# Two output banks for the expert items, a moved piece of the shared FFN, and five smaller moves

**Trace summary.** One profiled execution on the slowest core, in us unless ns is written; L12 is line 12 of the kernel. 1 busy time (PEld: TensorE's weight loads), 2 busy tenths in 40 slices (PEclk: granted clock), 3 DMA queues, 4 the chain that ended last, 5 costly groups with the idle time before them and its releaser, 6 DMA issues.

```text
span 332.0 us, 5195 instructions
## 1 busy us (share of the span) xinstructions
PE 251.5 (76%) x1310; PEld 192.4 (58%) x1311; DVE 170.2 (51%) x767; ACT 121.6 (37%) x321; POOL 124.0 (37%) x133
## 2 busy tenths in 40 slices
PE   6898868695968596596878887778587869588950
PEld 2466756574756484365755565656376558356950
DVE  4788866484656637243334444344333425233386
ACT  1786665544425111310234444343334425241210
POOL 1000074653727273563004552444443443653000
PEclk9999998876769587958979999898977969879995
DMA  8999711101101010133402322322322222102945
GB/s 262 435 170 285 255 55 34 48 32 35 40 24 48 17 59 24 48 102 95 109 19 67 88 80 75 80 64 64 79 56 65 72 64 56 55 32 81 393 142 177
DMA packets 26803, 33.05 MB, mean 100 GB/s; under 512 B 4493, under 2 KB 21008, under 8 KB 26656
## 3 DMA queue, kind: packets, MB, share of 16 engines
q1 hardware_dynamic: 20048, 21.69, 22.4%
q0 software_dynamic: 4128, 8.46, 7.7%
q10 hardware_dynamic: 2608, 2.68, 2.4%
HBM read 15.74 MB, written 12.75 MB: 86 GB/s over the span
## 4 chain that ended last, share of the span: by engine, by line
PE 43%; DVE 26%; issue 14%; another core or an unknown queue 11%; ACT 3%; DMA 1%; DVEq 1%; POOLq 0%
PE pKVN L1072 9%; PE pQ L1064 5%; PE pZ L1064 5%; PE pKV L883 4%; PE pN L873 4%; DVE ZB L527 2%; PE pKVN L873 2%; PE pKVN L923 2%; DVE X L836 2%; PE pT L1055 2%; DVE c_stat L487 2%; DVE top_i L581 1%; PE pN L1058 1%; DMA bo_row<-bo 1%
## 5 line engine op out<-in xcount | busy, mean ns | idle before, releaser
L333 POOL DMA_INDIRECT routed<-ZB,ROWS x64 | 61.6, 963 | 89.0 <-DVE ROWS L623 71.9
L343 POOL DMA_INDIRECT results<-Y x64 | 61.4, 960 | 88.9 <-DVE Y L729 66.7
L724 DVE SCALAR_TENSOR_TENSOR Y<-pKVN,XS,Y 128x128 f32 x80 | 28.1, 351 | 76.8 <-PE pKVN L1072 48.1
L1072 PE MATMUL pKVN<-WF,attT 128*128 x160 | 39.1, 329 | 18.5 <-DVE Y L724 9.8
L1072 PEld LDWEIGHTS pKVN<-WF,attT 128*128 128x128 f32 x160 | 28.6, 209 | 41.7 <-issue 39.3
L1064 PE MATMUL pQ<-WF,attT 128*128 x80 | 27.9, 434 | 2.0 <-ACT attT L434 1.7
L434 ACT COPY attT<-pT 128x256 f32<-128x256 f32 (+1 forms) x42 | 15.2, 362 | 35.9 <-PE pT L1058 19.7
L1064 PE MATMUL pZ<-WF,attT 128*128 x80 | 27.4, 427 | 1.3 <-issue 1.3
L883 PE MATMUL pKV<-WF,eq 128*128 128x128 f32 x128 | 20.0, 303 | 7.4 <-DVE X L740 7.4
L434 ACT COPY attT<-pN 128x256 f32<-128x256 f32 (+1 forms) x41 | 15.1, 368 | 27.3 <-PE pN L1058 11.8
L883 PEld LDWEIGHTS pKV<-WF,eq 128*128 128x128 f32 x128 | 18.2, 212 | 9.3 <-DVE eq L734 8.9
(11 more groups left out here) (159 smaller groups left out, 509.6 us busy)
## 6 DMA issues: line engine op xcount, KB each, us to landing
XS<-routed SPq DMA_DIRECT2D x80, 65.0 KB, 1.8
Y<-pad SPq DMA_DIRECT2D x1, 4160.0 KB
ZB<-results SPq DMA_DIRECT2D x8, 512.0 KB, 8.2
WF<-w_ffn SPq DMA_DIRECT2D x1, 3456.0 KB, 13.9
routed<-pad SPq DMA_DIRECT2D x33, 65.0 KB, 13.2
X<-x SPq DMA_DIRECT2D x8, 256.0 KB, 5.5
out<-X ACTq DMA_DIRECT2D x8, 256.0 KB, 2.1
routed<-ZB,ROWS POOLq DMA_INDIRECT x64
```

The lines of the kernel that those rows point to most:

```text
L333: nc.gpsimd.indirect_dma_start(routed, bass.IndirectOffsetOnAxis(ap=ROWS[:, q, t, k:k + 1], axis=0), Z[:, q, t, k, :], None).then_inc(scat ...
L343: nc.gpsimd.indirect_dma_start(results, bass.IndirectOffsetOnAxis(ap=Y[:, b * YROW + D:b * YROW + D + 1].bitcast(U32), axis=0), Y[:, b * Y ...
L724: nc.vector.scalar_tensor_tensor(part, pY, XS[:, j, D + 1:D + 2], part, ALU.mult, ALU.add).then_inc(s_y, 1)
L1072: nc.tensor.matmul(pY, xhT[:, (j + 3) % 2, 1, :], WF[:, 2 * EXP_DIM:][:, bass.ds(w, D)], start=True, stop=True).then_inc(s_D, 1)
```

**Starting point.**

- median of 3 runs: 337.36 us (332.27 to 339.33)
- profiled execution: 334.01 us, span 332.0 us
- mean granted TensorE clock: 0.863
- busy: TensorE products, VectorE, ScalarE, GpSimd: 251.5, 170.2, 121.6, 124.0 us
- attention and routing: about 0 to 142 us
- table, pads, early halves: about 142 to 168 us
- item loop: 168.7 to 301.4 us
- late halves, final sums, output: 301.4 to 332.0 us
- chain that ended last: PE 43%, DVE 26%, issue 14%, another core or an unknown queue 11%

**Task.**

```python
def _L0_attn_ref(x, wq, wk, wv, wo, bo):
    h = NUM_HEADS                      # 16 heads of 8
    q, k, v = (_split_heads(x @ w.T, h) for w in (wq, wk, wv))
    qf, kf = jax.nn.elu(q) + 1.0, jax.nn.elu(k) + 1.0
    denom = jnp.sum(qf * jnp.sum(kf, axis=-2)[:, :, None, :], axis=-1, keepdims=True) + EPS
    out = jnp.einsum('bhsd,bhde->bhse', qf, jnp.einsum('bhsd,bhse->bhde', kf, v)) / denom
    ...
    return out @ wo.T + bo

def _L0_ffn_ref(x, router_w, gate_up_w, down_w, shared_gate_w, shared_up_w, shared_down_w):
    logits = jnp.einsum('btc,ec->bte', x, router_w)
    top_vals, top_idx = jax.lax.top_k(logits, TOP_K)     # 2 of 16 experts
    gates = jax.nn.sigmoid(top_vals)
    ...                                                  # w_full: gate of each token and expert
    gate, up = jnp.split(jnp.einsum('nc,ech->neh', xf, gate_up_w), 2, axis=-1)
    out_all = jnp.einsum('neh,ehc->nec', jax.nn.silu(gate) * up, down_w)
    moe = jnp.einsum('ne,nec->nc', w_full, out_all)
    sg, su = (jnp.einsum('btc,sc->bts', x, w) for w in (shared_gate_w, shared_up_w))
    shared = jnp.einsum('bts,cs->btc', jax.nn.silu(sg) * su, shared_down_w)
    return moe + shared

x = x + _L0_attn_ref(_layernorm(x), ...)     # x: 16 sequences x 256 tokens x 128, float32
x = x + _L0_ffn_ref(_layernorm(x), ...)      # expert width 128, shared width 256
```

**Modification.** Seven things are changed. Items write their output alternately to two banks (`pY[0]`, `pY[1]`), so a down product waits for the item before last. The four gate and up parts of a turn's piece are issued together, before the turn's register loads, into one bank (`piece`). Six halves instead of seven are early, so eight are late. Six of the 16 pad DMAs go to ScalarE's queue. Filling products (`hold`: ones times ones, result unused) are added around the table and, behind a wait for the last early sum, before the item loop. The bias row is loaded by SyncE behind the third group of x, and its splitting moves behind the first statistics and into step 0. In the tail the final sums of the groups (`total`) are spread otherwise over the late halves, and the late halves wait for the last item's sum.

```diff
--- before.py
+++ after.py
@@ -33,13 +33,14 @@
 ITEMS = TURNS * BODY
 HALF = 2 * P
 HALVES = TOKENS // HALF
-AHEAD = 7
+AHEAD = 6
 PIECES = TURNS - 1
 AFTER = AHEAD + PIECES // 2
 WLEAD, YLEAD = 4, 5
 SPAN = 144
 PARTS = 3
 PAD_ROWS = 8
+ACT_PADS = 6
 YROW = D + 2
 T_ROW, T_EXP, T_Y = 0, 1, 2
 LAST = [b for b in range(BLOCKS) if b < 4 or b >= BLOCKS - 4 or (not 16 <= b < 52 and b % 2 == 1) or b % 4 == 3]
@@ -194,11 +195,12 @@
 
         pXH = [pT[:, 0:2 * P].rearrange("p (a c) -> p a c", a=2), pN[:, 2, :].rearrange("p (a c) -> p a c", a=2)]
         pGU = [pQ, pZ]
-        pY = pKVN[:, 0, 0:D]
+        pY = [pKVN[:, 0, 0:D], pN[:, 0, 0:D]]
 
         flat = lambda banks: banks.rearrange("p a c -> p (a c)")
         early = [(flat(pKVN[:, 2:4, :]), pT[:, :]), (pQ[:, :], flat(pKVN[:, 0:2, :])),
                  (flat(pN[:, 2:4, :]), flat(pN[:, 0:2, :]))]
+        piece = (pKVN[:, 2, :], pKVN[:, 3, :])
         late = [(flat(pKVN[:, 2:4, :]), flat(pN[:, 0:2, :])), (pQ[:, :], flat(pN[:, 2:4, :]))]
         pSD = pAT[:, 0:2 * D]
 
@@ -267,6 +269,11 @@
                 row, engines=(eng.engine,), min_val=0, max_val=most,
                 skip_runtime_bounds_check_because="the table is clamped where it is made")[1]
 
+        def pads(eng, first, count):
+
+            for at in values(eng, pad_at[0:1, :], EXPERTS * REGION)[first:first + count]:
+                eng.dma_start(routed[bass.ds(at, P), :], pad[:, 0, :]).then_inc(t_pads, 16)
+
         block = ctx.enter_context(nc.Block())
 
 
@@ -274,6 +281,8 @@
         def _(sp):
             for q in range(NQ):
                 sp.dma_start(quad(X, q).rearrange("p (b f) -> p b f", b=SPQ), x_v[q]).then_inc(s_x[q], 16)
+                if q == 2:
+                    sp.dma_start(bo_row[:, :], bo.to_broadcast([PARTS, D])).then_inc(s_bo, 16)
             sp.dma_start(WF[:, :], w_ffn).then_inc(s_wf, 16)
 
 
@@ -291,8 +300,7 @@
 
             sp.wait_ge(t_still, 16 * (EXPERTS + 1))
             sp.wait_ge(t_pad, 2)
-            for at in values(sp, pad_at[0:1, :], EXPERTS * REGION):
-                sp.dma_start(routed[bass.ds(at, P), :], pad[:, 0, :]).then_inc(t_pads, 16)
+            pads(sp, 0, EXPERTS - ACT_PADS)
 
             def rows(it):
                 return values(sp, table[0:1, T_ROW, bass.ds(it * BODY, BODY)], EXPERTS * REGION)
@@ -323,7 +331,6 @@
 
         @block.gpsimd
         def _(pool):
-            pool.dma_start(bo_row[:, :], bo.to_broadcast([PARTS, D])).then_inc(s_bo, 16)
             for q in range(NQ):
                 pool.wait_ge(c_rows, q + 1)
                 pool.wait_ge(c_pay, q + 1)
@@ -443,13 +450,17 @@
                 nc.scalar.activation(sh_s[:, 0:2 * width], banks[0][:, 0:2 * width], ACT.Silu).then_inc(h_silu, 1)
 
             for i in range(AHEAD):
+                if i == 3:
+                    act.wait_ge(t_still, 16 * (EXPERTS + 1))
+                    act.wait_ge(t_pad, 2)
+                    pads(act, EXPERTS - ACT_PADS, ACT_PADS)
                 shared(i, early[i % 3], HALF)
 
             def body(it, first):
                 for j in range(BODY):
                     n = it * BODY + j
                     if not first and j == 5:
-                        shared(it + (AHEAD - 1), late[0], P)
+                        shared(it + (AHEAD - 1), piece, P)
                     item_t(n, j, hid=not (first and j < 3))
                     if not (first and j < 1):
                         silu(n - 1, (j - 1) % BODY)
@@ -663,6 +674,9 @@
                     attend2(s - 1)
                 if this:
                     features_k(s, s % 2)
+                if s == 0:
+                    bias_rows()
+                if this:
                     features_q(s, s % 2)
                 if s == 0:
                     newton(2)
@@ -696,18 +710,17 @@
                                                        ident[0:PARTS, i:i + 1], bo_sum[:, i - 1, :],
                                                        ALU.mult, ALU.add).then_inc(s_parts, 1)
 
-            bias_parts()
             statistics(0)
             dve.wait_ge(s_cn, 16)
             nc.vector.tensor_copy(tri[:, :], CN[:, C_TRI:C_TRI + P]).then_inc(s_tri, 1)
             newton(0)
-            bias_rows()
             statistics(1)
             newton(1)
             dve.wait_ge(s_tok, 16)
             nc.vector.tensor_copy(Z[:, :, :, :, D],
                                   TOK[:, :].rearrange("p (q t k) -> p q t k", q=NQ, t=QUAD))
             statistics(2)
+            bias_parts()
             for s in range(NQ + 3):
                 step(s)
 
@@ -720,8 +733,9 @@
             def gather(n, j, y):
 
                 dve.wait_ge(s_D, n + 1)
+                wait(dve, s_y, n)
                 part = Y[:, bass.ds(y, D)]
-                nc.vector.scalar_tensor_tensor(part, pY, XS[:, j, D + 1:D + 2], part, ALU.mult, ALU.add).then_inc(s_y, 1)
+                nc.vector.scalar_tensor_tensor(part, pY[j % 2], XS[:, j, D + 1:D + 2], part, ALU.mult, ALU.add).then_inc(s_y, 1)
 
             def gather_row(n, j, y):
                 wait(dve, s_acc, n)
@@ -802,7 +816,7 @@
                 for j in range(BODY):
                     n = it * BODY + j
                     if not first and j == 6:
-                        shared_h(it + (AHEAD - 1), late[0], P)
+                        shared_h(it + (AHEAD - 1), piece, P)
                     if not first and j == 9:
                         shared_add(it + (AHEAD - 1), (it + (2 * AHEAD - 1)) * P, P)
                     if not (first and j < YLEAD):
@@ -840,7 +854,7 @@
             def due(k):
 
 
-                return min(NQ, max(0, 2 * k - 8))
+                return min(NQ, max(0, k - 3))
 
             for i in range(AFTER, HALVES):
                 shared_h(count_of(i), late[i % 2], HALF)
@@ -1068,8 +1082,8 @@
 
                 if not paired:
                     pe.wait_ge(s_xhT, n + 4)
-                wait(pe, s_y, n)
-                nc.tensor.matmul(pY, xhT[:, (j + 3) % 2, 1, :], WF[:, 2 * EXP_DIM:][:, bass.ds(w, D)],
+                wait(pe, s_y, n - 1)
+                nc.tensor.matmul(pY[j % 2], xhT[:, (j + 3) % 2, 1, :], WF[:, 2 * EXP_DIM:][:, bass.ds(w, D)],
                                  start=True, stop=True).then_inc(s_D, 1)
 
             def experts(it, count):
@@ -1077,15 +1091,15 @@
 
             def body(it, first):
 
+                if not first:
+                    pe.wait_ge(h_h, it + (AHEAD - 1))
+                    for part in range(4):
+                        gate_up_part(part, (it + (2 * AHEAD - 1)) * P, P, piece)
                 w = experts(it, BODY + WLEAD)
                 for j in range(BODY):
                     n = it * BODY + j
 
 
-                    if not first and j == 1:
-                        pe.wait_ge(h_h, it + (AHEAD - 1))
-                    if not first and 1 <= j <= 4:
-                        gate_up_part(j - 1, (it + (2 * AHEAD - 1)) * P, P, late[0])
                     if not first and j == 8:
                         shared_d(it + (AHEAD - 1), P)
                     transposes(n, it, j, hid=not (first and j < 3))
@@ -1099,9 +1113,11 @@
             pe.wait_ge(c_slot, NQ)
             nc.tensor.matmul(pZ[0:EXPERTS, 0:P], chosen_all[:, :], ones[:, :], start=True, stop=True)
             nc.tensor.matmul(pZ[0:1, 256:256 + EXPERTS], ones[:, 0:1], chosen_all[:, :], start=True, stop=True).then_inc(t_cnt, 1)
+            hold(pAT, 3)
             pe.wait_ge(t_cnts, 1)
             nc.tensor.matmul(pZ[0:EXPERTS, P:2 * P], CN[0:EXPERTS, C_CUM:C_CUM + EXPERTS], cnt_e[:, :],
                              start=True, stop=True).then_inc(t_end, 1)
+            hold(pAT, 2)
             shared_d(0, HALF)
             early_gu(3)
             pe.wait_ge(t_split, 1)
@@ -1125,6 +1141,8 @@
                 if i + 3 < AHEAD:
                     early_gu(i + 3)
             pe.wait_ge(t_table, 2)
+            pe.wait_ge(h_add, AHEAD)
+            hold(pAT, 6)
             body(0, True)
             with pe.Fori(1, TURNS) as it:
                 body(it, False)
@@ -1137,6 +1155,7 @@
                 down(ITEMS - 4 + k, BODY - 4 + k, w[k], paired=(k == 0))
 
 
+            pe.wait_ge(s_y, ITEMS)
             late_gu(AFTER)
             late_gu(AFTER + 1)
             for i in range(AFTER, HALVES):
```

**Effect.** Change in run time: -3.4%.

| | before | changed |
|---|---|---|
| median, first comparison (10 executions each) | 337.45 us | 324.1 us (321.75 to 328.98) |
| ratio to before | | 0.9661, 95% interval 0.959 to 0.9732 |
| ratio in a second comparison | | 0.9677, 95% interval 0.9586 to 0.9768 |
| profiled execution, span | 334.01, 332.0 us | 325.84, 324.0 us |
| mean granted TensorE clock of it | 0.863 | 0.877 |

The change makes the kernel 3.2 to 3.4% faster, about 11 us by the ratio (13.3 us by the medians of the first comparison). The ratios rest on undisturbed executions only, and the profiled one of the changed kernel was itself above the median, so its span shows 8 us.

A forecast was written before the change was run, and what follows sets the result against it. TensorE was taken to bound the kernel between 169 and 301 us, with waits along its products. Terms 4 + 5 + 3 + 0.5 + 1 - 1.5 = 12 us less, counted as 11: 326.5 us, range 318 to 335 us.

The forecast's parts named there:

- The bank: Item loop: a second output bank gives VectorE one item more of slack; 4 us less, part of it in the last items.
- The piece ahead of the register loads: Turn heads: eight products queued ahead of the register loads cover most of TensorE's stand; four turns at 1.2 us, 5 us.
- The clock: Item loop: low stretches of the granted clock follow gaps, so fewer gaps return 3 us more.
- The hand-over: Before the items: one early half fewer saves about 2.5 us, last-sum wait and six filling products cost 2; 0.5 us left.
- Bias rows and pads: Bias rows and pads moved aside give about 1 us.
- The tail: After the items: a late half more costs TensorE 2.6 us, the last-sum wait 0.8 us; only 1.5 us reaches the end.
- The strongest way to the other side: Dense changes only move the wait to VectorE, ScalarE's pads delay early halves, the extra late half is fully paid; about 341 us.

**Why the prediction was right in its total, and where its terms were off.**

The main cause of the gain is the second output bank. Four pairs of kernels that differ in the bank (two of them also in where the piece's products are put down and in one wait of the tail), one profiled execution each, show the item loop shorter by 6.6, 6.6, 6.0 and 4.0 us with two banks. Timed, the kernel with everything but the bank and the moved piece had 0.9881 of the time before (0.9836 to 0.9925), and the changed kernel beside it 0.9677 (0.9586 to 0.9768): 7 of 11 us hang on those two. The piece is the smaller of them: with only the piece put back between the items the kernel had 0.965 of the time before. The bank's own share of the whole time has no narrow interval: with the bank alone the kernel was 7.8 us faster at the median of four executions, and with only the bank taken back the ratio was 0.9761 (0.9557 to 0.9964).

- **Total.** 326.5 us was forecast, 11 us less, in a range of 318 to 335 us, and 324.1 us came, 11.4 us less by the ratio. The bound was named rightly: the item loop, paced by TensorE's products and their waits, gave most of it. That the sum came so close is luck in part: one term was much too large, two were too small, and they nearly cancelled.
- **The bank, forecast at 4 us: mis-sized, 4 to 6.6 us of the loop.** The forecast began from the 9.8 us that the page puts down to VectorE for the down products and took less than half. All 18.5 us of idle time before them were waits for the bank, as each ended 0.14 to 0.25 us after VectorE had emptied it. Besides, it missed the wait inside every quiet item, where an interval between items is called quiet up to 1.2 us. Such an item took 1.12 us with one bank and 0.87 to 0.97 us with two, and the difference stood in the length of the down products, 0.46 against 0.22 us on the chain, and in the idle time before their weight loads, of which the page before puts 39.3 us down to "issue" and which is 5.6 us in all after. But in these nine executions the faster items did not add up to a shorter loop. Outside the four turn heads and the last items it took 111.7, 112.5, 109.7 and 104.3 us with one bank and, in the same order of the pairs, 111.6, 111.8, 108.0 and 107.1 us with two. The heads and the end together gave 6.5, 5.9, 4.3 and 6.9 us. At a head the one bank puts two waits in a row, 2.10 us for VectorE's sum and then 1.55 us of register loads in one turn, and at the end nothing else fills the wait, as the forecast had said. That stalls elsewhere take the faster items' gain back is the likely reason for the rest; no run takes the stalls away.
- **The piece ahead of the register loads, forecast at 5 us: the step that failed.** It was argued that 1.4 to 2.1 us of standing at four turn heads would mostly be covered. The 2.1 us was a wait for the bank and not for registers; the register loads themselves stood 1.4 to 1.7 us. The products do cover most of that, but they are the piece's own 0.97 us, with 0.3 to 0.7 us of issue left behind them, so the stand at the head is as long as before (1.3 to 1.7 us against 1.4 to 1.7 us). The gain can only be what the piece no longer costs elsewhere. With two banks that is 0.9 us a turn, and the loop was 0.1 to 1.2 us shorter than with the piece between the items; the whole kernel with the piece left between the items had 0.965 of the time before and the changed one 0.966. With one bank the piece had been nearly free where it stood: it ran in the 0.24 us that each item lost to the bank, and a down product with a part of the piece behind it took 0.22 us and not 0.46 us. Yet there the loop was 3.2 us shorter with the piece ahead, 125.7 against 128.9 us, one execution each. The heads were 2.0 us longer, the first five intervals of the four turns 1.6 us shorter, and the rest came from fewer stalls in later items. Whether the moved piece has a part in that is open.
- **The clock, forecast at 3 us for fewer gaps.** The mean granted clock of the loop rose from 0.88 to 0.92, so it did rise. It was 0.88 to 0.90 in the four kernels without the filling products and 0.90 to 0.94 in the five with them, whatever the bank and the place of the piece. The gain at the clock thus goes with other parts than the gaps to which the forecast gave it. The Trainium skill says that the array's clock is released by activity and is half when the engine has been idle (TensorE: Matmul & The Clock Gate, Part 1: the HAM clock gate). The granted clock of 0.50 in the first late products, after a wait of 1.52 us in the second execution of the changed kernel, agrees with it.
- **The hand-over, forecast at 0.5 us: mis-sized, about 3 us.** From the first product that counts the tokens of the experts to the first item it took 27.3 to 29.0 us in four kernels with seven early halves and 25.0 to 27.6 us in five with six, 1.7 us less on average. The first turn, which the filling products go before, took 20.5 and 19.8 us without them and 18.5 and 18.4 us with them at one bank, and 20.4 and 19.3 against 17.7, 17.7 and 19.0 us at two: on average 1.7 us less each way. Its granted clock was 0.81 to 0.92 without them and 0.91 to 1.00 with them, so part of what the forecast gave to the clock lies here. Which of halves, pads and fillers gives how much was not taken apart.
- **Bias rows and pads, 1 us: open.** With the bias row moved alone the first transposes started at 10.20 and not 12.02 us, and the kernel took 0.9889 of the time before, with an interval from 0.954 to 1.024. Between the start and the counts nothing of it can be seen: in two kernels without it the counts began at 141.2 and 147.1 us, in seven with it at 139.6 to 143.3 us.
- **The tail, forecast at 1.5 us lost: right in mechanism.** One more late half was paid, 2.62 us of TensorE, with the spread additions hiding half of it: 31.7 us in three kernels with eight late halves against 30.4 to 31.2 us in three of four with seven. Before the first late product TensorE stood 1.16 us for the last item's sum, where 0.8 us had been forecast. Not forecast were 2.3 us more in both executions of the changed kernel. In one ScalarE began its first late silu 1.8 us after the products it waits for had ended; in the other TensorE waited 1.52 us for the last sum and restarted at half the clock. A kernel with seven late halves, two banks and the later bias row had 33.7 us too, and two close variants of the changed kernel had 31.7 us; why is open.
- **The strongest way to the other side**, VectorE's stalls setting the pace at 341 us, is half true. The stalls kept their length, TensorE now waits 11.0 us for VectorE's hidden activations and 6.7 us for ScalarE's copies, and inside the turns the faster items gained nothing in sum. But at the turn heads and in the last items one wait stood behind another, and there the second bank took one away.

**What to carry to other kernels.**

A wait that recurs in every item may stand in no idle column of the products: compare the length of the same product at different places, 0.46 against 0.22 us here, and the idle time of its weight load, before pricing a second bank. Filling a gap with work that ran almost for nothing in another gap promises little; ask what the moved work cost where it was. Before pricing a stand of an engine by its place, look at the instruction that ends it: the same "issue" was a wait for a bank at 2.10 us and a register load at 1.55 us. A stage with a few long stalls and many quiet steps is to be counted apart, since a faster step shortens only the quiet ones, and the stalls may take that back.

**What the runs showed of the hardware that was not expected.**

Executions of one kernel differ more than the parts of this change. The kernel before took 331.1 to 343.9 us in 24 executions on two chips, with granted clocks between 0.827 and 0.871, and the stretch from start to counts, with the same code in it, ended at 139.6, 142.3 and 143.3 us in three kernels.

Near items 5 to 9 of the second, third and fourth turns, in nearly every profiled execution, one item or more takes 2 to 5 us, once 6.7 us, instead of about 1, and the chain puts such stretches down to "another core or an unknown queue":

```profile
197.42 3.20 another core or an unknown queue
...
221.36 1.90 another core or an unknown queue
```

That is the chain of the kernel before; the whole chain has 11.3% of it before and 11.5% after. The Trainium skill says that the sequencer fetches its instructions through a DMA queue of its own and that a taken branch to a block not at hand stalls it (Runtime: NRT & Kernel Launch, Instruction fetch mechanics). No run here ties the stalls to such fetches. The profile's page of the kernel before lists 8 and 11 packets of kind "instruction" in two queues, and in its trace none of them starts between 182 and 202 us or between 206 and 253 us, where the two stretches above lie.
